# Reassociating a graph layer: aggregate the normalised tokens first, then multiply by W

**Trace summary.** How to read it: one execution, slowest core, us unless ns; L and a number is a source line. 1 busy time by engine, 2 the same in 40 slices (tenths; PEclk the granted TensorE clock), 3 DMA queues, 4 the chain that set the end, 5 groups by cost and what they waited for, 6 DMA issues and landing times.

```text
span 554.8 us, 15108 instructions
## 1 busy us (share of the span) xinstructions
PE 503.3 (91%) x3489; PEld 408.9 (74%) x3490; DVE 431.2 (78%) x1935; ACT 361.5 (65%) x819; POOL 364.0 (66%) x417
## 2 busy tenths in 40 slices
PE   1689999999999999999970799999999999999992
PEld 1567777767776777777640599999999999999992
DVE  5689999979998989999733577777777777777762
ACT  1578988978987888988850455555555555555550
POOL 3235888878887888888774065546666666665664
PEclk9999999999999999999995699999999999999997
DMA  4952233233233333211113333322322222233110
GB/s 124 293 140 84 84 109 118 75 104 106 80 108 88 99 107 118 78 35 37 44 45 95 79 89 81 84 72 77 88 79 81 78 82 75 80 83 85 42 39 16
DMA packets 68944, 48.28 MB, mean 87 GB/s; under 512 B 8964, under 2 KB 64521, under 8 KB 68882
## 3 DMA queue, kind: packets, MB, share of 16 engines
q1 hardware_dynamic: 57920, 29.17, 20.2%
q0 software_dynamic: 8448, 17.52, 9.3%
q10 hardware_dynamic: 2514, 0.92, 0.7%
HBM read 29.42 MB, written 18.66 MB: 87 GB/s over the span
## 4 chain that ended last, share of the span: by engine, by line
PE 65%; POOL 17%; issue 9%; DVE 5%; DMA 2%; ACT 1%; DVEq 0%; ACTq 0%; SPq 0%; POOLq 0%
POOL table L427 10%; PE ps_h L607 6%; PE ps_h L608 6%; PE ps_h L609 6%; PE ps_f L617 5%; PE ps_g L617 5%; PE ps_a L617 5%; PE ps_u L617 5%; PE ps_f L499 4%; POOL pow_out L410 3%; PE ps_x L598 3%; PE ps_u L509 3%; PE ps_g L539 3%; PE ps_h L527 3%; PE ps_h L528 3%
## 5 line engine op out<-in xcount | busy, mean ns | idle before, releaser
L455 POOL DMA_INDIRECT out_dram<-result,token x136 | 135.3, 995 | 78.8 <-DVE result L1068 50.4
L760 ACT ACTIVATE hidden<-ps_h,b_col 128x512 f32<-128x512 f32 x136 | 93.3, 686 | 91.7 <-PE ps_h L609 91.5
L427 POOL DMA_INDIRECT table<-rows,index x128 | 128.7, 1006 | 35.6 <-issue 35.3
L710 ACT ACTIVATE hidden<-ps_h,b_col 128x512 f32<-128x512 f32 x128 | 89.6, 701 | 8.1 <-PE ps_h L529 8.1
L410 POOL TENSOR_TENSOR pow_out<-pow_in,minus_half 128x8 f32<-128x8 f32 x32 | 53.5, 1672 | 39.3 <-DVE pow_in L901 38.9
L607 PE MATMUL ps_h<-yhat_hi,w_hi 128*128 128x512 f32 x136 | 65.5, 482 | 1.7 <-DVE yhat_lo L1030 1.5
L527 PE MATMUL ps_h<-x2hat_hi,w_hi 128*128 128x512 f32 x128 | 58.5, 457 | 4.7 <-issue 2.7
L608 PE MATMUL ps_h<-yhat_lo,w_hi 128*128 128x512 f32 x136 | 54.5, 401 | 0.0
L609 PE MATMUL ps_h<-yhat_hi,w_lo 128*128 128x512 f32 x136 | 54.3, 400 | 0.0
L687 ACT ACTIVATE feats<-ps_f,dinv 128x128 f32<-128x128 f32 x128 | 36.5, 368 | 23.5 <-PE ps_f L499 23.5
L528 PE MATMUL ps_h<-x2hat_lo,w_hi 128*128 128x512 f32 x128 | 50.7, 396 | 0.0
(11 more groups left out here) (138 smaller groups left out, 1237.4 us busy)
## 6 DMA issues: line engine op xcount, KB each, us to landing
rows_b<-table SPq DMA_DIRECT2D x132, 69.5 KB
x_in<-in_x_dram SPq DMA_DIRECT2D x32, 256.0 KB, 3.1
adj_in<-in_adj_dram SPq DMA_DIRECT2D x32, 256.0 KB, 3.7
out_dram<-result,token POOLq DMA_INDIRECT x136, 2.4
wd_sb<-in_L_ffn_Wd_dram SPq DMA_DIRECT2D x4, 512.0 KB, 8.4
table<-rows,index POOLq DMA_INDIRECT x128, 2.6
bd_all<-in_L_ffn_bd_dram SPq DMA_DIRECT2D x1, 512.0 KB, 7.0
table<-filler SPq DMA_DIRECT2D x5, 69.5 KB, 3.7
```

What stands on the lines that cost most here:

```text
L427: pool.indirect_dma_start(table, bass.IndirectOffsetOnAxis(ap=index[:, g.slot, t:t + 1], axis=0), rows[:, g.slot, t], None).then_inc(scatt ...
L455: pool.indirect_dma_start(out_rows, bass.IndirectOffsetOnAxis(ap=token[:, q.slot, t:t + 1], axis=0), result[:, q.slot, t], None, bounds_ch ...
L710: act.activation(hidden[:, 0, c], ps_h[c % 2][:], ACT.Gelu, bias=b1_col[:, c:c + 1]).then_inc(h_sb, 1)
L760: act.activation(hidden[:, q.slot2, c], ps_h[c % 2][:], ACT.Gelu, bias=b1_col[:, c:c + 1]).then_inc(bh_sb, 1)
```

**Timings so far.**

| What | Value |
|---|---|
| Time, median of three runs (lowest to highest) | 557.47 us (556.15 to 557.6) |
| Span of the profiled execution | 554.8 us |
| Its own time | not listed apart; the three runs above are the times |
| Stretch 28 to 278 us (stage A in its steady state), 250.00 us: busy | PE 244.79, DVE 225.63, ACT 214.62, POOL 197.42 us; granted PE clock 1.00 |
| Stretch 100 to 200 us, 100.00 us: busy | PE 97.75, DVE 89.79, ACT 85.15, POOL 81.65 us; granted PE clock 1.00 |
| Stretch 278 to 312 us (between the stages), 34.00 us: busy | PE 13.89, DVE 13.48, ACT 8.27, POOL 16.32 us; granted PE clock 0.73 |
| Stretch 312 to 552 us (stage B), 240.00 us: busy | PE 232.25, DVE 175.06, ACT 128.50, POOL 141.43 us; granted PE clock 0.98 |
| Start of the four `xhat` transposes (L481) in two turns | 150.35 and 158.47 us |

**Computes.**

```python
def gnn(h, adj, W, b):                       # h: normalised x
    d = sum(adj, -1) ** -0.5                 # 0 where the degree is 0
    norm_adj = adj * d[:, :, None] * d[:, None, :]
    return relu(norm_adj @ (h @ W.T + b))

def ffn(h):                                  # h: normalised x, one row per token
    H = gelu(h @ W1 + b1)                    # 128 -> 512
    probs = softmax(H @ Wg + bg)             # 8 experts
    e = argmax(probs)
    return probs[e] * (H @ Wd[e] + bd[e])    # 512 -> 128

x = x + gnn(layernorm(x), adj, W, b)
x = x + ffn(layernorm(x))
```

**Change tried.** The graph layer is computed as (A · dinv · xhat) · W. The normalisation of a token now multiplies by `dinv` as well (`scale1`, `shift1`), and the tokens are the weights of the first matmul (`mix`), with the transposed adjacency moving, so that the aggregate comes out transposed and can be the weights of the multiplication by W (`linear`). The transposes of `xhat` and their copy are gone; one copy of 512 columns takes the place of four scaled evictions. Since the features of a normalised token sum to zero, each is raised by one ahead of the scaling, and W is shifted by a constant per output row so that the row's sum is its bias; the bias matmul and the three-way split of the bias are gone. VectorE makes the shifted W once, and the order of TensorE's list changes as shown. Declarations are left out of the diff.

```diff
...
-    sp.wait_ge(gnn_b_step, 5)
-    for part in range(3):
-        sp.dma_start(gnn_b3[part:part + 1], gnn_b_part[:, part].rearrange("a t f -> a (t f)")
-                     ).then_inc(gnn_b_in, 16)
...
 @block.tensor
 def _(pe):
     pe.wait_ge(const_pool, 3)
-    pe.wait_ge(gnn_in, 16 * 2)
-    pe.transpose(ps_f[:, 0:P], gnn_w_sb[:], ident[:]).then_inc(wt_ps, 1)
-    pe.wait_ge(wt_sb, 1)
+    def adj_transposes(g):
+        pe.wait_ge(a_load[g.slot], 16 * (g.nth + 1))
+        after(pe, at_sb, g.n)
+        for t in range(T):
+            last = pe.transpose(ps_a[:, t * P:(t + 1) * P], adj_in[:, g.slot, t], ident[:])
+        last.then_inc(at_ps, 1)
+    def fold_transpose():
+        pe.wait_ge(fold_step, 3)
+        pe.transpose(ps_r[:, 0:P], gnn_w_fold[:], ident[:]).then_inc(wt_ps, 1)
+    def mix(g):
         pe.wait_ge(xhat_ok, g.n + 1)
         pe.wait_ge(xhat_act, g.n + 1)
-        after(pe, at_sb, g.n)
-        for t in range(T):
-            last = pe.transpose(ps_a[:, t * P:(t + 1) * P], xhat[:, t], ident[:])
-        last.then_inc(xt_ps, 1)
-    def adj_transposes(g):
-        pe.wait_ge(a_load[g.slot], 16 * (g.nth + 1))
-        pe.wait_ge(xt_sb, g.n + 1)
-        for t in range(T):
-            last = pe.transpose(ps_a[:, t * P:(t + 1) * P], adj_in[:, g.slot, t], ident[:])
-        last.then_inc(at_ps, 1)
-    def features(g):
-        pe.wait_ge(xt_sb, g.n + 1)
+        pe.wait_ge(at_sb, g.n + 1)
+        after(pe, m_sb, g.n)
+        for t in range(T):
+            last = pe.matmul(ps_f[:, t * P:(t + 1) * P], xhat[:, t], adj_t[:, t], start=True, stop=True)
+        last.then_inc(m_ps, 1)
+    def linear(g):
+        pe.wait_ge(m_sb, g.n + 1)
         if g.fixed and g.n == 0:
-            pe.wait_ge(gnn_b_in, 16 * 3)
-        after(pe, f_sb, g.n)
-        pe.matmul(ps_f[:], ones[0:3, :], gnn_b3[:], start=True, stop=False, skip_group_check=True)
-        for t in range(T):
-            last = pe.matmul(ps_f[:, t * D:(t + 1) * D], xhat_t[:, t * P:(t + 1) * P], gnn_wt[:],
-                             start=False, stop=(t == T - 1), skip_group_check=True)
-        last.then_inc(f_ps, 1)
-    def aggregate(g):
-        pe.wait_ge(f_sb, g.n + 1)
-        pe.wait_ge(at_sb, g.n + 1)
+            pe.wait_ge(wt_sb, 1)
         after(pe, agg_ok, g.n)
         for t in range(T):
-            last = pe.matmul(ps_u[:, t * D:(t + 1) * D], adj_t[:, t], feats[:, t], start=True, stop=True)
+            last = pe.matmul(ps_u[:, t * D:(t + 1) * D], mixed_t[:, t * P:(t + 1) * P], gnn_wt[:],
+                             start=True, stop=True)
         last.then_inc(u_ps, 1)
...
     def body(k, c):
-        nxt, cur, two, three = (group(k, c + d) for d in (1, 0, -2, -3))
+        cur, two, three = (group(k, c + d) for d in (0, -2, -3))
         if two:
             x2_transposes(two)
         if cur:
             adj_transposes(cur)
+        if isinstance(k, int) and c == 0:
+            fold_transpose()
         if three:
             gate(three)
         if cur:
-            features(cur)
-        if two and not cur:
-            hidden_chunk(two, 0)
+            mix(cur)
         if three:
             logits(three)
-        if two and cur:
+        if two:
             hidden_chunk(two, 0)
-        if two:
             hidden_chunk(two, 1)
         if cur:
-            aggregate(cur)
+            linear(cur)
         if two:
             hidden_chunk(two, 2)
+            hidden_chunk(two, 3)
         if three:
             ranks(three)
-        if nxt:
-            xhat_transposes(nxt)
-        if two:
-            hidden_chunk(two, 3)
...
-    act.dma_start(gnn_b_row[:], gnn_b.rearrange("(a f) -> a f", a=1)).then_inc(gnn_in, 16)
+    act.dma_start(gnn_b_col[:], gnn_b.rearrange("(f a) -> f a", a=1)).then_inc(gnn_in, 16)
...
     def adj_copy(g):
         act.wait_ge(at_ps, g.n + 1)
+        after(act, m_ps, g.n)
+        act.copy(adj_t[:].rearrange("p t m -> p (t m)"), ps_a[:]).then_inc(at_sb, 1)
+    def mixed_copy(g):
+        act.wait_ge(m_ps, g.n + 1)
         after(act, u_ps, g.n)
-        act.copy(adj_t[:].rearrange("p t m -> p (t m)"), ps_a[:]).then_inc(at_sb, 1)
-    def feats_copy(g):
-        act.wait_ge(f_ps, g.n + 1)
-        act.wait_ge(dinv_ok, g.n + 1)
-        after(act, u_ps, g.n)
-        for t in range(T):
-            last = act.activation(feats[:, t], ps_f[:, t * D:(t + 1) * D], ACT.Copy,
-                                  scale=dinv[:, g.slot2, t:t + 1])
-        last.then_inc(f_sb, 1)
+        act.copy(mixed_t[:], ps_f[:]).then_inc(m_sb, 1)
+    def fold_copy():
+        act.wait_ge(wt_ps, 1)
+        act.copy(gnn_wt[:], ps_r[:, 0:P]).then_inc(wt_sb, 1)
...
+    def fold_gnn_b():
         dve.wait_ge(gnn_in, 16 * 2)
...
+        dve.tensor_reduce(gnn_w_sum[:], gnn_w_sb[:], AX_X, ALU.add).then_inc(fold_step, 1)
+        dve.wait_ge(fold_step, 1)
+        dve.tensor_scalar(gnn_w_shift[:], gnn_w_sum[:], gnn_b_col[:, 0:1], -1.0 / D,
+                          ALU.subtract, ALU.mult).then_inc(fold_step, 1)
+        dve.wait_ge(fold_step, 2)
+        dve.tensor_scalar(gnn_w_fold[:], gnn_w_sb[:], gnn_w_shift[:, 0:1], None, ALU.add).then_inc(fold_step, 1)
...
         def normalize_tile(t):
             if nxt:
-                last = dve.tensor_scalar(xhat[:, t], x_in[:, nxt.slot, t], mean1[:, t:t + 1],
-                                         pow_out[:, t:t + 1], ALU.subtract, ALU.mult)
+                last = dve.tensor_scalar(xhat[:, t], x_in[:, nxt.slot, t], scale1[:, t:t + 1],
+                                         shift1[:, t:t + 1], ALU.mult, ALU.add)
                 if t == DVE_TILES - 1:
                     last.then_inc(xhat_ok, 1)
...
             after(dve, agg_ok, nxt.n - 1)
             dve.scalar_tensor_tensor(dinv[:, nxt.slot2], deg[:, nxt.slot2], 0.0, pow_out[:, T:2 * T],
                                      ALU.not_equal, ALU.mult).then_inc(dinv_ok, 1)
-            after(dve, xhat_act, nxt.n)
-            dve.scalar_tensor_tensor(shift1[:], mean1[:], -1.0, pow_out[:, 0:T], ALU.mult, ALU.mult
-                                     ).then_inc(shift1_ok, 1)
-            after(dve, xt_ps, nxt.n)
+            dve.scalar_tensor_tensor(ms1[:], mean1[:], -1.0, pow_out[:, 0:T], ALU.mult, ALU.mult
+                                     ).then_inc(scale1_ok, 1)
         if three:
             dve.wait_ge(choose_step, 5 * three.n + 2)
             dve.tensor_tensor(below, logit[:], top[:].rearrange("p (t a) -> p t a", a=1).to_broadcast(
                 [P, T, E]), ALU.subtract).then_inc(choose_step, 1)
-        normalize_tile(0)
+        if nxt:
+            after(dve, xhat_act, nxt.n)
+            dve.wait_ge(dinv_ok, nxt.n + 1)
+            dve.tensor_tensor(scale1[:], pow_out[:, 0:T], dinv[:, nxt.slot2], ALU.mult)
+            dve.wait_ge(scale1_ok, nxt.n + 1)
+            dve.scalar_tensor_tensor(shift1[:], ms1[:], 1.0, dinv[:, nxt.slot2], ALU.add, ALU.mult
+                                     ).then_inc(shift1_ok, 1)
         if three:
             dve.wait_ge(choose_step, 5 * three.n + 3)
             dve.scalar_tensor_tensor(cand[:], below, 0.0, first_wins[:], ALU.is_equal, ALU.mult
                                      ).then_inc(choose_step, 1)
-        normalize_tile(1)
+        if nxt:
+            dve.wait_ge(shift1_ok, nxt.n + 1)
+            after(dve, m_ps, nxt.n)
+        normalize_tile(0)
         if three:
             dve.wait_ge(choose_step, 5 * three.n + 4)
             dve.tensor_reduce(best[:], cand[:], AX_X, ALU.max).then_inc(choose_step, 1)
-        for t in range(2, DVE_TILES):
+        for t in range(1, DVE_TILES):
             normalize_tile(t)
```

More of the change, by code:

```diff
@@ L85, in moe_gnn_kernel @@
         gnn_wt = sb("gnn_wt", [P, D])
[L86 to L89, removed]
+        gnn_b_col = sb("gnn_b_col", [P, 1])
+        gnn_w_sum = sb("gnn_w_sum", [P, 1])
+        gnn_w_shift = sb("gnn_w_shift", [P, 1])
+        gnn_w_fold = sb("gnn_w_fold", [P, D])
         w1_sb = sb("w1_sb", [P, HID])
@@ L109, in moe_gnn_kernel @@
         mean1 = sb("mean1", [P, T])
+        ms1 = sb("ms1", [P, T])
+        scale1 = sb("scale1", [P, T])
         shift1 = sb("shift1", [P, T])
@@ L115, in moe_gnn_kernel @@
         xhat = sb("xhat", [P, T, D])
-        xhat_t = sb("xhat_t", [P, GT])
+        mixed_t = sb("mixed_t", [P, GT])
         adj_t = sb("adj_t", [P, T, P])
-        feats = sb("feats", [P, T, D])
         agg = sb("agg", [P, T, D])
@@ L188, in moe_gnn_kernel @@
         gnn_in = sem("gnn_in")
-        gnn_b_step = sem("gnn_b_step")
-        gnn_b_in = sem("gnn_b_in")
+        fold_step = sem("fold_step")
         ffn_in = sem("ffn_in")
@@ L211, in moe_gnn_kernel @@
         shift1_ok = sem("shift1_ok")
[L212 to L215, removed]
+        scale1_ok = sem("scale1_ok")
+        m_ps = sem("m_ps")
+        m_sb = sem("m_sb")
         u_ps = sem("u_ps")
@@ L471, in _ @@
             pe.wait_ge(const_pool, 3)
-            pe.wait_ge(gnn_in, 16 * 2)
```

(73 more changed lines are left out.)

**Forecast.** The prediction took TensorE to bound the kernel before and VectorE after; 557.5 - 5 (stage A's groups) - 4 (the start) = 548.5 us, range 542 to 555.

**Effect.** The edit saved 1.7% of the run time.

The changed kernel takes 547.89 us, the median of four runs (547.01 to 549.07), beside 557.54 us of the kernel before (556.15 to 557.83): a ratio of 0.9831 with a 95% interval of 0.9808 to 0.9854, or 9.65 us less. The profiled executions agree: spans of 554.8 and 545.3 us. The last scatter of stage A, which everything in stage B waits for, is issued at 298.50 us before and at 289.31 us after. So 9.2 of the 9.5 us of span are gained before stage B begins.

What follows compares the result with a forecast made beforehand.

Steps and rivals of the forecast that it cites:

- 5 us in the groups: Stage A's groups: each falls by about 0.37 - 0.2 = 0.17 us, or 5 us over some 31 groups.
- 4 us at the start: First group's chain without overlap: token copy, adjacency wait, token transposes, bias matmul and longer bias split leave, about 4 us.
- The step that TensorE bounds the kernel before: Stage A before the change: the chain of waits runs almost wholly through TensorE, 8.12 us a group.
- The step that VectorE becomes the limit after the change: Stage A after the change: VectorE, with 0.37 us slack and 0.2 us new work a group, becomes the limit.
- The loss that the forecast feared most: Stage A: VectorE pays 0.6 us for new operations, adding 0.23 us a group, and TensorE loses clock: about 562 us.
- room of 0.43 us in every group: Stage A: GpSimd waits 5.3 us for VectorE, in four places, so it can shrink by at most 0.43 us a group.
- VectorE's two stops of about 2 us at its loop's edge stay: VectorE's loop in stage A: its two stops of about 2 us at the loop's edge remain after the change.
- a wait for the adjacency's transposes: First group's chain: a wait of 1.09 us for the adjacency's transposes leaves the path.
- The forecast's caution on this: Stage A: TensorE alone would give back 26 us, but not that much is expected, as two other engines are nearly full.

**Why the forecast time was right and half of its reasons were wrong.**

The forecast was 548.5 us, from 5 us in the groups and 4 us at the start; 547.89 us was measured. That the sum came out is luck. Of the 9 us that the forecast counted on, the traces show 5.0 us (3.4 in the groups, 1.6 at the start), and 4.5 us came from two things that it put at nothing (3.2 from stops that vanished, 1.3 behind the last group's power). The change gained by three things.

**The groups of stage A: 3.4 us, because the limit moved from TensorE to GpSimd.** Without the stops of the next point, a group took 211.72 / 26 = 8.14 us before and 208.31 / 26 = 8.01 us after, 3.41 us over 26 groups. The step that TensorE bounds the kernel before was right. Without the stops TensorE was busy 199.97 of 200 us there, and with the bias matmul's 0.32 us alone left out a group fell by 0.26 us. With GpSimd's second power of a group replaced by a cheap multiplication, the kernel before stayed at a ratio of 1.0017 (0.9992 to 1.0042), and GpSimd only waited more. The step that VectorE becomes the limit after the change, so that a group gets 0.17 us shorter, was wrong in the engine and near in the size. With the same replacement in the changed kernel the time fell by 5.5 us, from 547.9 to 542.4 us, and a group from 8.01 to 7.85 us. So GpSimd's list sets the time, and VectorE's, with its wait for GpSimd's first power in it, stands only 0.16 us behind. The loss that the forecast feared most didn't come: VectorE was busy 7.57 us a group before, without the stops (186.02 of 200 us at 8.14 us a group), and 7.56 us after (188.62 at 8.01), and the granted clock stayed at 1.00 from 60 to 260 us.

The reading that failed is that of GpSimd's waits. The forecast took 5.3 us of waiting between 100 and 200 us as room of 0.43 us in every group. Two of these four waits, of 2.4 us each, were the shadow of VectorE's two stops, so in the other groups there was almost no room. GpSimd's own rows of that stretch (count, busy us, mean ns, idle before) said so:

```profile
L427 POOL DMA_INDIRECT table<-rows,index x48 | 48.2, 1005 | 13.0 <-issue 13.0
L410 POOL TENSOR_TENSOR pow_out<-pow_in,minus_half 128x8 f32<-128x8 f32 x12 | 20.1, 1673 | 5.5 <-DVE pow_in L901 5.3
L415 POOL TENSOR_TENSOR rows<-pow_in,minus_half 128x4 f32<-128x4 f32 x12 | 12.2, 1020 | 0.0
L424 POOL TENSOR_TENSOR rows<-rows,group_tokens 128x4 f32<-128x4 f32 x12 | 2.4, 204 | 0.0
```

Summed over the 12 groups that they count, they give (48.2 + 20.1 + 12.2 + 2.4 us busy + 13.0 us of issue) / 12 = 7.99 us a group, 0.15 us below TensorE's 8.14.

**Two stops that vanished by the place of a loop: about 3 us.** The forecast said that VectorE's two stops of about 2 us at its loop's edge stay; they went. They have nothing to do with the algebra. When 23 instructions that do nothing were put ahead of the loop in the kernel before, the stops went and the time fell from 557.8 to 554.8 us (ratio 0.9963, 0.9938 to 0.9988). When 48 were put ahead of the loop in the changed kernel, the stops came back (1.71 and 1.67 us) and the time rose from 547.9 to 551.6 us. Between 110 and 200 us the instruction queue moved nine packets in the two kernels with stops and none in the two without. In the Trainium skill, "Runtime: NRT & Kernel Launch", section "Instruction fetch mechanics", a taken branch to a place that is not in the window of pages held waits until it has been fetched; the traces agree, with 1.7 to 2.1 us of stop at each of the two turns. The change added instructions ahead of that loop, and this moved it.

**The start and the end: 1.6 and 1.3 us.** The forecast was 4 us at the start, from steps that leave the first group's chain. The chain there did get shorter: the first group's last graph-layer matmuls start at 15.06 us instead of 17.80, although its adjacency came 1.3 us later. The term of 4 us was mis-sized: by the 6th group's power 1.6 us were left. (The 1.09 us that it called a wait for the adjacency's transposes are the four transposes themselves; they do leave the chain.) One thing that it left out is the loads. Before, the queue of loads held back group 2 until the bias had been split, and issued it at 11.44 us. That wait went with the split, and now group 2 is loaded right behind the first two groups. The timeline of SyncE's queue after the change:

```profile
2.40 0.51 SPq L332 DMA_DIRECT2D adj_in<-in_adj_dram  x1
2.95 0.53 SPq L329 DMA_DIRECT2D x_in<-in_x_dram  x1
3.52 1.55 SPq L332 DMA_DIRECT2D adj_in<-in_adj_dram  x1
5.11 1.39 SPq L329 DMA_DIRECT2D x_in<-in_x_dram  x1
6.55 0.90 SPq L332 DMA_DIRECT2D adj_in<-in_adj_dram  x1
```

These loads are issued while the first adjacency, at 1.29 us, is still on its way, and it took 5.34 us to land instead of 4.00. The first power started at 8.26 to 9.05 us in the four traces of the changed kernel and its variants, and at 7.43 to 7.90 us in the four of the kernel before and its variants. That these loads are the cause is read from the timelines; no run held them back.

The other is TensorE's slow start, which lasted longer after the change. In the chain of waits of the changed kernel (start, length, engine, tile, line) the eight matmuls that multiply the tokens by the adjacency read:

```profile
28.16 2.04 PE ps_f L486 x8
...
36.55 1.13 PE ps_f L486 x8
```

In the kernel before, eight matmuls of the same size took 1.16 us from 22.56 us on. The fifth power came 8.27 us behind the fourth where it took 7.16 us before, with 0.80 us of waiting by VectorE for the aggregate in that stretch. The granted clock reads 1.00 in both traces, so only the durations show it, and why the rise came later is not shown. It need not be the change: with nothing but the loop moved in the kernel before, eight matmuls of the aggregation still took 2.08 us at 26.24 us, and the 6th power came 1.3 us later. So the 1.6 us of single traces are uncertain by about that much.

Of the 1.3 us at the end, which the forecast put at nothing, 1.0 us lies between the last power and the last scatter of stage A (37.35 us before, 36.32 us after); its cause was not separated.

**Most of what TensorE was spared bought nothing.** The forecast's caution on this was right: 0.81 us less in TensorE's list would have been 26 us, and a group gained 0.13 us. Two experiments show how little of the change was needed. A matmul of three rows, meant to be as long as the bias matmul, put back into the changed kernel raised a group only from 8.01 to 8.04 us. And the kernel before with its loop moved and only the bias matmul left out took 544.9 us, 7.88 us a group, which is less than the whole change. With the bias matmul gone, GpSimd has no wait left for its first power between 60 and 260 us, so the transposes and copies that the reassociation also removes should bring next to nothing more; this is argued, as no run took them away on their own. The whole change is 0.13 us a group behind; 0.10 us of it are GpSimd's rows, with scatters of 1020 ns in the changed kernel and 985 ns there. Why they are longer stays open.

**What to carry to other kernels.**

Before pricing what a shorter list on the limiting engine brings, sum each other engine's rows over one turn, issue included, and divide by the turns that the rows count: a wait that stands in only a few turns can be the shadow of a stop, and is not room in every turn. When a profile shows a stop at a loop's turn that nothing in the program explains, look at the instruction queue's packets in that stretch and move the loop with a few idle instructions before believing any gain or loss of that size. Check also what a removed wait in the queue of loads lets run early: here later loads then ran beside the one that the first group needs.

**What the runs showed of the hardware.**

- A loop of VectorE can cost a stop of 1.7 to 2.1 us at each turn or none, by where it begins in the list: 23 idle instructions ahead of it took both stops away, and the loop itself was the same in both runs. 48 idle instructions ahead of the changed kernel's loop brought two stops.
- A GpSimd power took 1.67 us for 8 columns and 1.0 us for 4, and a multiplication of the same 4 columns 0.19 us. A scatter of 128 rows took 0.95 to 1.28 us in the 26 groups counted of the changed kernel, with 0.30 us of issue between two, and the long ones stood at the first and the fourth place of a group (1.12 and 1.04 us in the mean, 0.96 us at the other two).
- Early in an execution eight 128x128 matmuls took 2.04 to 2.08 us, and later 1.05 to 1.16 us, while the granted clock reads 1.00 throughout. The last slow eight began at 17.80 us in the kernel before, at 26.24 us in the same kernel with the loop moved and at 28.16 us in the changed kernel.
